# Wide attentions: keys and queries through ScalarE's ring, maxima's scores in two 64-row groups

**Profiler page.** The page is one execution under the profiler, slowest core; times in us unless marked ns, Lnnn a source line. Parts: engine busy times, 40 slices in busy tenths (PEclk is TensorE's granted clock), DMA queues, the critical chain, the costliest instruction groups (busy, mean ns, idle before and its releaser), DMA issues. The chain is left out here.

```text
span 6388.4 us, 70513 instructions
## 1 busy us (share of the span) xinstructions
PE 5446.6 (85%) x25520; PEld 3249.6 (51%) x25520; DVE 4201.2 (66%) x7564; ACT 2481.5 (39%) x4246; POOL 1350.3 (21%) x799
## 2 busy tenths in 40 slices
PE   5888888888788868886888779999699969999798
PEld 2433334433444436664677534343388843333687
DVE  5666666554666668786777755555476766666787
ACT  3455544542555531111122134445444425545222
POOL 1443344440333322221222300000000022222000
PEclk8999999999999989897999879999899979999899
DMA  1000000000000000003000042323100023332000
GB/s 50 4 4 4 4 4 4 1 5 5 20 7 7 4 14 1 1 1 119 1 1 1 20 73 40 70 47 60 45 1 1 1 47 73 73 70 37 26 1 27
DMA packets 121232, 155.02 MB, mean 24 GB/s; under 512 B 18739, under 2 KB 75509, under 8 KB 120629
## 3 DMA queue, kind: packets, MB, share of 16 engines
q1 hardware_dynamic: 120886, 150.51, 10.7%
HBM read 112.72 MB, written 37.75 MB: 24 GB/s over the span
## 5 line engine op out<-in xcount | busy, mean ns | idle before, releaser
L416 POOL TENSOR_TENSOR l0x_SU<-l0x_SU,l0x_PT 128x1024 f32<-128x1024 f32 x192 | 462.7, 2410 | 340.7 <-ACT l0x_PT L632 339.6
L1423 DVE TENSOR_REDUCE l2x_negm<-l2x_d 128x2 bf16<-128x1024 f32 x256 | 315.0, 1231 | 251.0 <-PE l2x_d L1178 244.3
L1423 DVE TENSOR_REDUCE l3x_negm<-l3x_d 128x2 bf16<-128x1024 f32 x256 | 311.5, 1228 | 156.1 <-PE l3x_d L1175 152.1
L632 ACT ACTIVATE l0x_PT<-l0x_a 128x512 f32<-128x512 f32 x512 | 279.8, 595 | 343.4 <-PE l0x_a L522 340.5
L799 DVE TENSOR_REDUCE l0x_mpart<-l0x_d 128x2 f32<-128x1024 f32 x256 | 305.8, 1217 | 144.9 <-PE l0x_d L492 140.9
L1291 ACT ACTIVATE l2x_PT<-l2x_a 128x512 f32<-128x512 f32 x512 | 278.0, 595 | 299.9 <-PE l2x_a L1206 299.2
L1291 ACT ACTIVATE l3x_PT<-l3x_a 128x512 f32<-128x512 f32 x512 | 278.0, 595 | 225.1 <-PE l3x_a L1206 225.0
L2650 PE MATMUL l1c_d<-l1f_XS,l1c_CT 128*128 128x256 f32 x1024 | 258.3, 403 | 59.1 <-DVEq L2157 40.6
L533 PE MATMUL l0x_o<-l0x_PT,l0x_V 128*64 128x512 f32 x1024 | 298.6, 663 | 8.3 <-ACT l0x_OS L638 8.3
L521 PE MATMUL l0x_a<-l0x_QA,l0x_KHI 128*128 128x512 f32 x512 | 243.3, 475 | 63.8 <-ACT l0x_PT L632 63.8
L2296 ACT ACTIVATE l1a_LC<-l1a_LC 128x512 f32<-128x512 f32 x134 | 84.6, 632 | 519.2 <-DVEq L2239 519.2
(11 more groups left out here) (561 smaller groups left out, 14073.7 us busy)
## 6 DMA issues: line engine op xcount, KB each, us to landing
l1b_EW<-in_L_expert_w SPq DMA_DIRECT2D x16, 1024.0 KB, 9.3
l2x_scr<-l2x_KN SPq DMA_DIRECT2D x16, 1024.0 KB, 4.3
l3x_scr<-l3x_KN SPq DMA_DIRECT2D x16, 1024.0 KB, 4.3
l2x_KD<-l2x_scr SPq DMA_DIRECT2D x96, 128.0 KB, 6.6
l2x_QD<-l2x_scr SPq DMA_DIRECT2D x96, 128.0 KB, 9.3
l3x_KD<-l3x_scr SPq DMA_DIRECT2D x96, 128.0 KB, 5.8
l3x_QD<-l3x_scr SPq DMA_DIRECT2D x96, 128.0 KB, 8.7
X<-in_x SPq DMA_DIRECT2D x1, 4096.0 KB, 14.2
```

Of the source, the lines that this page charges most:

```text
L416: nc.gpsimd.tensor_tensor(total, so_far, PT[:, i % NPAIR, :, :], ALU.add).then_inc(s_su, 1)
L632: nc.scalar.activation(PT[:, i % NPAIR, e, :], A.slot(fill)[:, :], ACT.Exp).then_inc(A.emptied, 1)
L1423: nc.vector.tensor_reduce(dst[:, 2 * h:2 * h + 2, 0], out[:, :, :], AX.X, ALU.max, negate=True)\
```

**Starting point.**

- median of 3: 6403.27 us
- profiled execution: 6390.22 us, span 6388.4 us
- TensorE, VectorE, ScalarE, GpSimd busy, whole span: 85%, 66%, 39%, 21%
- TensorE, VectorE, ScalarE, GpSimd busy, 500 to 1000 us (stage 1): 425, 321, 248, 200 us of 500; granted clock 0.95
- the same, 2000 to 2200 us (stage 3): 171, 127, 99, 69 us of 200; granted clock 0.99
- first and last maxima product of stage 1; last output product: 87.7 us, 1362.8 us; 1404.7 us
- the same of stage 3: 1628.9 us, 2303.3 us; 2333.6 us

**Computes.**

```python
# stage 1: latents = layernorm(x); context = ctx_1024 (8 x 512 x 256)
xn = layer_norm(x, gamma_x, beta_x); ln = layer_norm(latents, gamma_l, beta_l)
q = ln @ Wq                                   # (b, 512, 8*64)
k_x, v_x = split(xn @ Wkv); k_l, v_l = split(ln @ Wkv)
k_x = rope_rotate_k(k_x)
k = concat([k_x, k_l]); v = concat([v_x, v_l])         # 1024 keys a head
out = softmax(q * scale @ k.T) @ v @ Wo
# stage 3: q from layernorm(x), k and v from ctx_1024, 512 keys a head, no rope
out = softmax((x @ Wq) @ (context @ Wk).T * scale) @ v @ Wo + bo
```

**Patch.** The keys from the context (kc), the keys from the latents or the only keys (kl) and the queries (q) are made in ring A, one bank each. ScalarE copies each bank to SBUF (ROT and SW, KF, QF) and empties it; the split into high parts (ScalarE) and low parts (VectorE) then reads SBUF. The maxima's scores use only rows 64e to 64e+63 of QA and KHI, that is, the product of the high parts, each head in its own half of the rows. The reciprocal goes straight to AT, and the output of a batch is made in two halves. The order of steps is laid out anew.

```diff
+    if KC == 8:
+        ahead, maxima = 3, {1: [3], 2: [4], 3: [5], 4: [6], 5: [7]}
+        made = {0: ["kc"], 1: ["q"], 2: ["kr", "kl"], 3: ["ql", "kch"], 4: ["kll"], 5: ["kcl"]}
+        first_maxima = {6: [0], 7: [1, 2]}
+        at_sum, at_row, at_out = 4, 6, ((0, 7), (1, 1))
+    else:
+        ahead, maxima = 2, {1: [2], 2: [3]}
+        made = {0: ["kl"], 1: ["q", "kll"], 2: ["ql"]}
+        first_maxima = {3: [0, 1]}
+        at_sum, at_row, at_out = 2, 3, ((0, 3), (1, 1))
...
-        return [step] if step[0] in ("mr", "v") else []
+        return [step] if step[0] in ("mr", "v", "kc", "kl", "q") else []
...
-        return [step] if step[0] in ("xT", "cT", "k", "q", "mx", "sm", "out") else []
+        return [step] if step[0] in ("xT", "cT", "mx", "sm", "out") else []
...
                     for e in range(2):
-                        last = pe.matmul(Dv.slot(step)[:, e, :], QA[:, n % SLOTS, e, qc * P:(qc + 1) * P],
-                                         KHI[:, n % SLOTS, e, kh * S:(kh + 1) * S], start=True, stop=True)
+                        rows = slice(HALF * e, HALF * e + HALF)
+                        last = pe.matmul(Dv.slot(step)[:, e, :], QA[rows, n % SLOTS, e, qc * P:(qc + 1) * P],
+                                         KHI[rows, n % SLOTS, e, kh * S:(kh + 1) * S], start=True, stop=True)
...
-                    for t in range(T):
+                    for t in range(2 * i, 2 * i + 2):
...
+                elif kind == "kc":
                     n = step[1]
-                    Dv.wait_filled(act, step)
-                    if rope:
-                        if n:
-                            act.wait_ge(s_rot, n)
-                        for q in range(4):
-                            ins = nc.scalar.copy(SW[32 * q:32 * q + 32, :], Dv.slot(step)[32 * (q ^ 1):32 * (q ^ 1) + 32, 0, :])
-                        ins.then_inc(s_sw, 1)
+                    A.wait_filled(act, step)
+                    if n:
+                        act.wait_ge(s_kc, n)
+                    nc.scalar.copy(ROT[:, :], A.slot(step)[:, :])
+                    for q in range(4):
+                        ins = nc.scalar.copy(SW[32 * q:32 * q + 32, :], A.slot(step)[32 * (q ^ 1):32 * (q ^ 1) + 32, :])
+                    ins.then_inc(A.emptied, 1)
...
+                elif kind == "kl":
+                    n = step[1]
+                    A.wait_filled(act, step)
+                    if n:
+                        act.wait_ge(s_kl, n)
+                    nc.scalar.copy(KF[:, :], A.slot(step)[:, :]).then_inc(A.emptied, 1)
+                    A.wait_emptied(act, step)
+                    for e in range(2):
+                        for r in range(2):
+                            ins = nc.scalar.copy(KHI[HALF * r:HALF * r + HALF, n % SLOTS, e, KS - S:KS],
+                                                 KF[HALF * e:HALF * e + HALF, :])
+                    ins.then_inc(s_kp, 1)
                 elif kind == "q":
...
+                    nc.scalar.copy(QF[:, :], A.slot(step)[:, :]).then_inc(A.emptied, 1)
+                    A.wait_emptied(act, step)
                     for e in range(2):
                         rows = slice(HALF * e, HALF * e + HALF)
-                        nc.scalar.copy(QA[rows, n % SLOTS, e, :], Dv.slot(step)[rows, 0, :])
-                        ins = nc.scalar.copy(QB[rows, n % SLOTS, e, :], Dv.slot(step)[rows, 0, :])
+                        nc.scalar.copy(QA[rows, n % SLOTS, e, :], QF[rows, :])
+                        ins = nc.scalar.copy(QB[rows, n % SLOTS, e, :], QF[rows, :])
...
-                    ch.step(nc.vector.tensor_tensor(ROT[:, :], Dv.slot(("k", n))[:, 0, :], cos[:, :], ALU.mult))
+                    ch.step(nc.vector.tensor_tensor(ROT[:, :], ROT[:, :], cos[:, :], ALU.mult))
...
-                        ins = nc.vector.tensor_tensor(QA[other, n % SLOTS, e, :], Dv.slot(("q", n))[rows, 0, :],
+                        ins = nc.vector.tensor_tensor(QA[other, n % SLOTS, e, :], QF[rows, :],
                                                       QA[rows, n % SLOTS, e, :].bitcast(F32), ALU.subtract)
...
-                    nc.vector.reciprocal(R[:, :], Dv.slot(step)[:, 0, :]).then_inc(Dv.emptied, 1)
+                    nc.vector.reciprocal(AT[:, n % NS, :], Dv.slot(step)[:, 0, :]).then_inc(Dv.emptied, 1)
```

More of the change, by code:

```diff
@@ L195, in wide_order @@
     opening = norm(0) + [("xT", 0), ("cT", 0)]
     for m in range(2):
-        (k, kl, kc), q, ql = produce(m)
-        opening += k + kl + q + ql + kc
+        opening += [(kind, m) for p in range(KC) for kind in made.get(p, [])]
     opening += [("v", 0, kc) for kc in range(KC)]
     opening += [("mx", 0, f) for f in range(F)] + [("mr", 0)] + [("mx", 1, f) for f in range(ahead)]
-    for n in range(N + 1):
+    for n in range(N):
         b, s = n // NS, n % NS
[L203 to L258, removed]
@@ new lines, in wide_order @@
+        for p in range(KC):
+            if p >= 2:
+                put(n, p, ("pv", n, p - 2))
+                if s == NS - 1 and b + 1 < B:
+                    put(n, p, ("v", b + 1, p - 2))
+            elif n:
+                put(n, p, ("pv", n - 1, KC - 2 + p))
+                if s == 0:
+                    put(n, p, ("v", b, KC - 2 + p))
+                if p == 1:
+                    put(n, p, ("oc", n - 1))
+            if n + 2 < N:
+                put(n, p, *[(kind, n + 2) for kind in made.get(p, [])])
+            if n + 1 < N:
+                put(n, p, *[("mx", n + 1, f) for f in maxima.get(p, [])])
+            if n and p == at_sum:
+                put(n, p, ("sm", n - 1))
+            if n and p == at_row:
+                put(n, p, ("at", n - 1))
+            if n + 1 < N and p == at_row:
+                put(n, p, ("mr", n + 1))
+            if n + 2 < N:
+                put(n, p, *[("mx", n + 2, f) for f in first_maxima.get(p, [])])
@@ new lines, in wide_order @@
+        if n and s == 0:
+            for i, (step, p) in enumerate(at_out):
+                put(n + step, p, ("out", b - 1, i))
+        if s == 0 and b + 1 < B:
+            first = NS * b - NS // 2 if b else 0
+            end = (NS * b + 2) * KC - 3
+            items = norm(b + 1)
+            for i, item in enumerate(items):
+                put(0, first * KC + 1 + i * (end - first * KC - 1) // len(items), item)
+            put(NS * b + 1, KC - 2, ("xT", b + 1), ("cT", b + 1))
+    for kc in (KC - 2, KC - 1):
+        put(N, 0, ("pv", N - 1, kc))
@@ L259, in wide_order @@
+    put(N, 0, ("oc", N - 1), ("sm", N - 1), ("at", N - 1), ("out", B - 1, 0), ("out", B - 1, 1))
     steps = opening
@@ L291, in fills_a @@
             return [("st", step[1], 2 * step[2] + e) for e in range(2)]
-        return [step] if step[0] in ("mr", "v") else []
+        return [step] if step[0] in ("mr", "v", "kc", "kl", "q") else []
     def fills_d(step):
-        return [step] if step[0] in ("xT", "cT", "k", "q", "mx", "sm", "out") else []
-    emptying = [{"kl": ("k",) + s[1:], "ql": ("q",) + s[1:]}.get(s[0], s) for s in order
-                if s[0] in ("xT", "cT", "kl", "ql", "mx", "sm", "out")]
-    assert emptying == [f for s in order for f in fills_d(s)]
+        return [step] if step[0] in ("xT", "cT", "mx", "sm", "out") else []
     with ExitStack() as ctx:
@@ L319, in wide_attention_stage @@
             ROT, SW = sb("ROT", [P, S]), sb("SW", [P, S])
+        KF, QF = sb("KF", [P, S]), sb("QF", [P, S])
         ones = sb("ones", [P, HALF])
@@ L327, in wide_attention_stage @@
         SU = sb("SU", [P, 2, 2, S])
-        OS, R = sb("OS", [P, S]), sb("R", [P, S])
+        OS = sb("OS", [P, S])
         AT = sb("AT", [P, OC, S])
@@ L345, in wide_attention_stage @@
         s_xn, s_cl, s_cols = sem("xn"), sem("ctxnorm"), sem("columns")
-        s_sw, s_rot, s_kh, s_kp, s_qh = sem("swapped"), sem("rotated"), sem("ctx_keys_hi"), sem("keys_hi"), sem("queries_hi")
-        s_kc, s_nm = sem("ctx_keys_lo"), sem("negmax")
+        s_rot, s_kh, s_kp, s_qh = sem("rotated"), sem("ctx_keys_hi"), sem("keys_hi"), sem("queries_hi")
+        s_kc, s_kl, s_ql, s_nm = sem("ctx_keys_lo"), sem("keys_lo"), sem("queries_lo"), sem("negmax")
         s_pv, s_su, s_os, s_at, s_ob = sem("pv"), sem("expsum"), sem("osum"), sem("attnT"), sem("out_bias")
@@ L450, in _ @@
                     columns(step, CN)
-                elif kind in ("k", "q"):
+                elif kind in ("kc", "kl", "q"):
                     n = step[1]
-                    if n % NS == 0 and kind == "k":
-                        Dv.wait_emptied(pe, ("cT", n // NS))
-                    if n == 0 and kind == "k":
+                    Dv.wait_emptied(pe, ("cT", n // NS))
+                    if n == 0:
                         if split:
@@ L460, in _ @@
                             pe.wait_ge(s_scale, 1)
-                    Dv.wait_room(pe, step)
+                    A.wait_room(pe, step)
                     cols = slice(n % NS * P, (n % NS + 1) * P)
                     if kind == "q":
```

(86 more changed lines are left out.)

14 lines of the change are left out of this document (3 added, 11 removed).

**Effect.** The kernel now needs 1.6% more time.

The changed kernel takes 6513.68 us (median of 4, 6486.72 to 6517.51) against 6408.38 us before (6400.0 to 6415.85): a ratio of 1.0156, 95% interval 1.0124 to 1.0187. It is slower by about 105 us, where 135 us of gain were forecast.

The account below looks back on a forecast made before the run. TensorE, issuing in order, was taken to set the pace by its work and its waits for VectorE and ScalarE. Gains of 60 + 30 + 65 less 20 gave 135 us: 6268 us, range 6180 to 6380.

Parts of the forecast that it names:

- Each step saves up to 0.235 us: 60 and 30 us: Maxima steps, both wide attentions: two 64-row groups at once save 60 us over 256 steps and 30 us over 128.
- VectorE's differences go from 0.69 to about 0.87 us, another 40 us; 20 us reach TensorE: Wide attentions: slower VectorE differences add 40 us; of this and ScalarE's added copies, 20 us reaches TensorE.
- Keys and queries no longer hold a double bank: 50 and 15 us back: TensorE's idle time behind the double banks: 50 us comes back in the first wide attention, 15 us in the second.
- three named waits: First wide attention, before the change: 93 us for keys' products, 116 us for swapped keys, 107 us for maxima's scores.
- ScalarE's copies, some 100 us: Wide attentions: three copies a pair in the first, two in the second, 0.6 us each; with slower splits, some 100 us.
- The rival: ScalarE's five copies in the exponentials' three-bank ring hold TensorE 1 us more a burst; with slower differences, 6450 us; slower: 0.13.

**Why the prediction was wrong.**

It forecast 6268 us, 135 us faster; the kernel takes 6513.68 us, 105 us more than the 6408.38 us before.

**The main cause** is that VectorE's work runs beside GpSimd's additions and stands ahead of results that TensorE waits for. GpSimd sums the exponentials in additions of 2.4 us that read SBUF, and a VectorE instruction with two SBUF operands that meets one waits. In the first attention the change made this worse in two ways. It gave two SBUF operands to differences that had one in PSUM (the low parts of the queries and of the latents' keys): their means rose from 688 ns to 1117 and 1042 ns, 47 us together. And its new order of steps made work that read SBUF all along meet more of the additions: the context keys' low parts rose from 893 to 1464 ns and the product with the sine from 681 to 1564 ns, 61 us together. VectorE is busy for 81 us more there (908 against 828 us), though it does as much: with GpSimd's additions cut from 1024 columns to 16 in both kernels, which leaves most of each sum out, it is 736.9 and 736.8 us. TensorE's idle stretches of 3 us and more went from 48 to 169 us, and it runs at 1.2 GHz for 294 us instead of 174.

Three runs show it. With GpSimd's additions replaced by fills of ones that take as long and only write, the differences took 686 ns, the first attention 1224.5 us instead of 1381.4, and the kernel 6312.73 us. With the additions cut to 16 columns in both kernels, the changed one was 22 us faster than the one before (6300.82 and 6323.18 us), where it had been 105 us slower. With just the keys' low parts moved behind the maxima's row, the stage took 1305.5 us and the kernel 6429.39 us. The last run also tells two waits of TensorE apart. The one before the maxima's row comes with the place of the keys' low parts (84.6 us in stretches of 1.5 us and more, 9.6 with them moved, about 60 without the contention). The one before the sums comes with the contention (60.5 us, 64.4 with the low parts moved, none with the additions cut). The changed operands were not tried in the old order, so how the loss divides between operands and order stays open.

The Trainium skill's "SBUF — State Buffer", under "Who interferes with whom", has the same mechanism: a VectorE instruction with two SBUF inputs contends with a GpSimd one that reads SBUF, not with one that only writes. For these differences the runs agree on both halves: 1042 to 1464 ns beside additions, 686 ns beside fills.

Point by point:

- **"Each step saves up to 0.235 us: 60 and 30 us"** failed. It took the pitch of like products for what a pair would save and left out the change from 128 to 64 rows and back. The pair takes 0.51 instead of 0.72 us, but a lone step between 128-row products saves 0.03 us, and the groups alone in the kernel before made it 0.26% slower instead of 90 us faster.
- **"VectorE's differences go from 0.69 to about 0.87 us, another 40 us; 20 us reach TensorE"** is the step that lost the case. The mean of 0.87 us of the differences with two SBUF operands was taken as the price of SBUF. It was a mix (over the first attention, 54 at 686 ns and 6 at 2758 ns, these 6 begun during a GpSimd addition). Its size therefore depends on what GpSimd does at that moment. In the changed kernel the differences with a changed operand took 47 us more in the first attention and 23 us more in the second, 70 instead of 40. The differences and the sine product whose operands didn't change were put at nothing and took another 61 us. And that VectorE has idle time on average didn't help: TensorE waits for the maxima behind this work, and its long idle stretches grew by 121 us.
- **"Keys and queries no longer hold a double bank: 50 and 15 us back"** was right in direction only in the first attention: with GpSimd's additions cut to 16 columns in both kernels, the changed stage is 27 us shorter (1202.3 against 1229.7), the second 9 us longer (711.7 against 702.6). Two of the three named waits did shrink (93 to 51 us for the keys' products; the swapped keys' 116 us are gone), while VectorE's wait for maxima's scores grew from 107 to 276 us. The idle time of TensorE before the exponentials' first product, 56 us in stretches of 1.5 us and more, is gone too; whether the freed double bank or the output in halves did that was not tried. But TensorE's wait moved to the maxima's row, the sums and, in the second attention, the maxima behind the reciprocal (7.2 to 47.9 us).
- **ScalarE's copies, some 100 us**, were sized rightly (66 and 42 us more). They didn't make the first attention slower: they are there in full in the kernel with the additions cut to 16 columns, whose first attention is 27 us shorter than that of the kernel before with the same cut. In the second attention, 9 us longer with that cut, their part is open.
- **The rival**, ScalarE's burst in the ring of three holding TensorE, was not what made the first attention slower; VectorE was. The slower differences stood in that sentence too, without the reason.
- **The second attention** lost 36 us. TensorE is idle there for as long as before (104 and 106 us) but busy for 33 us more, as the time at 1.2 GHz went from 20 to 136 us; its idle time lies in longer stretches, 28 of them (60.5 us in stretches of 1.5 us and more) before maxima products, most behind the reciprocal, where none was. About 29 of the 36 us come back with GpSimd's additions cut to 16 columns (740.3 to 711.7) and 12 with the maxima on 128 rows (740.3 to 727.8). In both the time at 1.2 GHz falls (136 to 89 and 92 us). How these two share the loss when both are mended was not tried, nor was a kernel with the low parts later and the maxima on 128 rows.

**What to carry to other kernels.**

Before moving an operand from PSUM to SBUF, see what GpSimd runs beside the instruction, and split the mean of a like instruction by that: a mean of 893 ns with a minimum of 682 is a wait, not a rate. Price a tiled product by the distance between the products before and behind it, with the change of shape in it. Look at GpSimd also when you only move VectorE's work in time: here the instructions whose operands didn't change lost more (61 us) than those that moved to SBUF (47 us). Put VectorE work that isn't urgent behind the step that TensorE waits for, since here a late VectorE cost twice, once as idle TensorE (168.6 instead of 48.0 us in long stretches) and once in its clock (294 instead of 174 us at 1.2 GHz). Count long idle stretches and not idle time alone: the second attention had the same idle time in longer pieces, and lost 36 us.

**What the runs showed that I had not expected.**

- Cutting GpSimd's sums to 16 columns gives the kernel before 85 us too (6323.18 us, ratio 0.9855), though TensorE's products hardly ever wait for the additions themselves (2.1 us, once, from 300 to 1400 us): VectorE's busy time in the first attention falls from 827.7 to 736.8 us.
- Even VectorE's 128x4 steps of the norms wait behind a GpSimd addition: in the changed kernel one at 915.00 us took 2.06 us, until an addition ended, where the same kind takes 0.17 us. Fills that only write hold up some of the norms' steps as well: those of the kind TENSOR_SCALAR took 81 us beside fills and 55 us beside additions of 16 columns, in the first attention.
- Overlapping two 64-row products went with a lower granted clock of the second attention, 0.96 instead of 0.99 in the kernel before, with VectorE and ScalarE busy as long as ever (452.0 and 356.4 us). TensorE's busy time fell from 601 to 591 us there, and its idle stretches of 1.5 us and more grew from 35 to 73 us; that these lowered the clock is likely but not shown.
